# Reordered front of an eight-core attention and feed-forward kernel: setup rows, first norm, table load and first maxima

## What was changed

- GpSimd makes the centred rows and the position and ones rows (iota, memset) before it waits for the identity, and the decay parts after the first selection copy and not after the third.
- The identity is loaded alone, ahead of all the attention matrices; before, it came with one of them. The small feed-forward constants move from the front to the first weight load, and `rope` and `qkscale` are issued behind the four transfers of the centred rows.
- The first norm (centring, square, variance, logarithm, root, scale) runs in two halves of 256 columns, with 2 warming matmuls in the middle for 3. VectorE scales behind `wrapped`, no longer ahead of it.
- ScalarE loads the log/exp table behind its copies of the selected operands and not between the first two of its casts of parts.
- For the first two pieces of maxima ScalarE issues one of the two transfers itself, right behind its copy to `mT`; SyncE issues the other.
- The positions in the tables are made anew on a scale 20 times finer. Most keep their order; layer 0's loads, all of layer 1's loads (now together behind the first `cross`) and the making of `f_rot` (`tables`) move.

```diff
@@ -83,6 +83,7 @@
 PV_BANK, MISC_BANK = 6, 7
+MAX_BY_TWO = 2
@@ -117,37 +118,39 @@
...
- 'load0': (5822, 5912, 6002, 6710, 8674, 8796),
- 'load1': (13390, 13480, 13570, 13692, 13782, 18050),
- 'tables': (4492, 6328, 9848, 10806),
- 'warm': (3933, 4165, 4325, 5157)}
...
+ 'load0': (99080, 155400, 157200, 175080, 176880, 179320),
+ 'load1': (245761, 245762, 245763, 245764, 245765, 245766),
+ 'tables': (91120, 108200, 264680, 360480),
+ 'warm': (79940, 84620, 87780, 104620)}
...
@@ -608,7 +611,8 @@
         def ln_place(n, share=0):
 
             if n == LN_ATT:
-                return slice(0, TOK), ps[:, 0, :], ps[:, 1, :]
+                cols = slice(HALF * share, HALF * share + HALF)
+                return cols, ps[:, share, 0:HALF], ps[:, 2 + share, 0:HALF]
             if n < LN_LAYER:
                 bank = ps[:, TAIL_LN[n - LN_FFN], :]
                 return half_cols(n - LN_FFN), bank[:, 0:HALF], bank[:, HALF:TOK]
@@ -625,6 +629,13 @@
             for slot in (n for n in range(len(Q_PARTS)) if (Q_PARTS, K_PARTS)[side][n] == p3):
                 queue.dma_start((qP, kP)[side][slot:P:SLOTS, :, :], part[:, side, p3, :]).then_inc(a_packed, 16)
 
+        def max_rows(queue, i, par):
+
+            phase, first, n = MAX_PIECES[i]
+            queue.dma_start((qS if first < PICKED else qP)[extra_rows(par, EXTRA_Q, MAX_DIM), first:first + n,
+                                                           phase_cols(phase)],
+                            mT[3 * n * par:3 * n * (par + 1), i % 2, :]).then_inc(a_max_in[i], 16)
+
         def extra_rows(par, slot, dim):
 
             top = WIN * par + SLOTS * dim + slot
@@ -655,8 +666,8 @@
         def _(sp):
             sp.dma_start(xT[:], d["x"]).then_inc(x_in, 16)
             sp.dma_start(center, d["center"]).then_inc(front_in, 16)
-            sp.dma_start(mats[:, 6:8], d["mats"][:, 5:7]).then_inc(ident_in, 16)
-            sp.dma_start(mats[:, 1:6], d["mats"][:, 0:5]).then_inc(mats_in, 16)
+            sp.dma_start(ident, d["mats"][:, 6]).then_inc(ident_in, 16)
+            sp.dma_start(mats[:, 1:7], d["mats"][:, 0:6]).then_inc(mats_in, 16)
             for par in range(2):
                 sp.dma_start(causal_in[rows_of(par)],
                              d["masks"][:, 0:2, :].rearrange("(h r) s q -> r h s q", h=2)).then_inc(causal_loaded, 16)
@@ -667,6 +678,9 @@
             full = (HID // P) * P
 
             def load_weights(l, n, done):
+                if l == 0 and n == 0:
+                    for dst, name in ((b2[:], "b2"), (ln_gb[:], "ln_gb"), (b1[:], "b1")):
+                        sp.dma_start(dst, d[name]).then_inc(done, 16)
                 if n == 0:
                     sp.dma_start(wqkv[l][:, 0:2 * CH * P], d["wqkv"][l, :, 0:2 * CH * P]).then_inc(done, 16)
                 if n == 1:
@@ -681,16 +695,13 @@
                 if n == 5:
                     sp.dma_start(w2[l][0:HID - full, HID // P, :], d["w2"][l, full:HID]).then_inc(done, 16)
 
-            for dst, name in ((b2[:], "b2"), (ln_gb[:], "ln_gb"), (b1[:], "b1")):
-                sp.dma_start(dst, d[name]).then_inc(layer_in, 16)
-            sp.dma_start(rope[:], d["rope"]).then_inc(rope_in, 16)
-            sp.dma_start(qkscale[:], d["qkscale"]).then_inc(rope_in, 16)
-
             sp.wait_ge(a_filled, 2)
             sp.wait_ge(dec_filled, 2)
             for par in range(2):
                 sp.dma_start(qP[extra_rows(par, EXTRA_Q, 0), :, :], centred).then_inc(a_packed, 16)
                 sp.dma_start(kP[extra_rows(par, EXTRA_K, 0), :, :], centred).then_inc(a_packed, 16)
+            sp.dma_start(rope[:], d["rope"]).then_inc(rope_in, 16)
+            sp.dma_start(qkscale[:], d["qkscale"]).then_inc(rope_in, 16)
             sp.wait_ge(dec_filled, 4)
             for side, dst, slot in ((0, kP, EXTRA_Q), (1, qP, EXTRA_K)):
                 for par in range(2):
@@ -705,12 +716,9 @@
             pack(sp, 1, 2)
             def max_in(i):
 
-                phase, first, n = MAX_PIECES[i]
                 sp.wait_ge(a_maxT_sb, i + 1)
-                for par in range(2):
-                    sp.dma_start((qS if first < PICKED else qP)[extra_rows(par, EXTRA_Q, MAX_DIM), first:first + n,
-                                                                phase_cols(phase)],
-                                 mT[3 * n * par:3 * n * (par + 1), i % 2, :]).then_inc(a_max_in[i], 16)
+                for par in range(1 if i < MAX_BY_TWO else 2):
+                    max_rows(sp, i, par)
 
             def cross_v(j):
 
@@ -755,6 +763,14 @@
             pool.memset(eps[:, 1:2], 0.5 * NORM2_SHIFT * 0.6931471805599453).then_inc(fills, 1)
             pool.memset(pick[:], 0.0).then_inc(picks_made, 1)
             pool.memset(pick_dec[:], 0.0).then_inc(picks_made, 1)
+            pool.iota(centred, pattern=[[1, TOK]], base=-HALF, channel_multiplier=0,
+                      allow_small_or_imprecise_dtypes=True).then_inc(dec_filled, 1)
+            pool.wait_ge(dec_filled, 1)
+            pool.iota(dec_rows[ONES_ROW:POS_ROW + 1, :], pattern=[[1, TOK]], base=-HALF, channel_multiplier=0,
+                      allow_small_or_imprecise_dtypes=True).then_inc(dec_filled, 1)
+            pool.wait_ge(dec_filled, 2)
+            pool.memset(dec_rows[ONES_ROW:ONES_ROW + 1, :], 1.0).then_inc(dec_filled, 1)
+            pool.wait_ge(dec_filled, 3)
             pool.wait_ge(picks_made, 2)
             pool.wait_ge(ident_in, 16)
             heads = pick_dec[ONES_ROW:POS_ROW + 1].rearrange("p s n (a d z) -> p s n a d z", a=2, z=SLOTS)
@@ -763,14 +779,6 @@
                 source = ident[ONES_ROW:POS_ROW + 1, row:row + 1].unsqueeze(2).unsqueeze(3)
                 pool.tensor_copy(into, source.broadcast_to([2, PICKED, 2, 3])).then_inc(picks_made, 1)
             pool.wait_ge(picks_made, 5)
-            pool.iota(centred, pattern=[[1, TOK]], base=-HALF, channel_multiplier=0,
-                      allow_small_or_imprecise_dtypes=True).then_inc(dec_filled, 1)
-            pool.wait_ge(dec_filled, 1)
-            pool.iota(dec_rows[ONES_ROW:POS_ROW + 1, :], pattern=[[1, TOK]], base=-HALF, channel_multiplier=0,
-                      allow_small_or_imprecise_dtypes=True).then_inc(dec_filled, 1)
-            pool.wait_ge(dec_filled, 2)
-            pool.memset(dec_rows[ONES_ROW:ONES_ROW + 1, :], 1.0).then_inc(dec_filled, 1)
-            pool.wait_ge(dec_filled, 3)
 
             def decay_coefficients():
 
@@ -801,7 +809,7 @@
                 into = pick[:, side, p3].rearrange("p n (b z) -> p n b z", z=SLOTS)[:, :, :, slots]
                 source = by_pair.unsqueeze(3).broadcast_to([P, PICKED, P // SLOTS, into.shape[3]])
                 pool.tensor_copy(into, source).then_inc(picks_made, 1)
-                if side == 0 and slots == slice(5, 6):
+                if side == 0 and slots == slice(0, 3):
                     decay_parts()
             for side, slot, top in ((0, EXTRA_K, DEC_ROWS // 2), (1, EXTRA_Q, 0)):
                 for pair in range(PICKED):
@@ -875,13 +883,19 @@
                 act.wait_ge(ln_cent[n], share + 1)
                 act.activation(sq[:, cols], cent, ACT.Square).then_inc(ln_sq[n], 1)
 
-            def ln_rsqrt(n, share=0):
-
+            def ln_logarithm(n, share=0):
                 cols, _, var = ln_place(n, share)
                 act.wait_ge(ln_var[n], share + 1)
                 act.activation(rstd[:, cols], var, ACT.Ln, bias=eps[:, 0:1]).then_inc(ln_log[n], 1)
+
+            def ln_root(n, share=0):
+                cols, _, _ = ln_place(n, share)
                 act.wait_ge(ln_log[n], share + 1)
                 act.activation(rstd[:, cols], rstd[:, cols], ACT.Exp, scale=-0.5).then_inc(ln_rstd[n], 1)
+
+            def ln_rsqrt(n, share=0):
+                ln_logarithm(n, share)
+                ln_root(n, share)
 
             act.dma_start(angle_in[:, 0:3], d["angle"][:, TOK:TOK + 3]).then_inc(angle_loaded, 16)
             act.dma_start(angle_in[:, 3:5], d["angle"][:, 0:2]).then_inc(angle_loaded, 16)
@@ -889,11 +903,15 @@
             act.preload_act_table_set(LOG_EXP)
             act.wait_ge(angle_loaded, 32)
             act.activation(gate[:, 0:1], angle_in[:, 0:1], ACT.Exp, scale=-1.0).then_inc(gate_exp, 1)
-            ln_square(LN_ATT)
+            for share in range(2):
+                ln_square(LN_ATT, share)
             act.wait_ge(dec_loaded, 16)
             act.activation(dec[:, 0:2], dec_in[:, 0:2], ACT.Exp, scale=-1.0).then_inc(gate_exp, 1)
             act.wait_ge(fills, 2)
-            ln_rsqrt(LN_ATT)
+            for share in range(2):
+                ln_logarithm(LN_ATT, share)
+            for share in range(2):
+                ln_root(LN_ATT, share)
 
             act.wait_ge(angle_steps, 6)
             act.activation(a_sin, theta[:, 3, :], ACT.Sin, scale=angle_in[:, 1:2]).then_inc(angle_sin, 1)
@@ -906,8 +924,7 @@
 
             act.wait_ge(a_rot, 1)
             act.copy(part[:, 0, 0, :], rot[:, 0, :]).then_inc(a_hi, 1)
```

(158 more changed lines are left out.)

23 lines of the change are left out of this document (added), and 6 rows, old and new, of the table ATT.

## What the kernel has to compute

```python
def _layernorm(x, axis=-1, eps=1e-05):
    m = jnp.mean(x, axis=axis, keepdims=True)
    v = jnp.var(x, axis=axis, keepdims=True)
    return (x - m) / jnp.sqrt(v + eps)
...
        q_rot = _rotate(q, cos, sin)
        k_rot = _rotate(k, cos, sin)
        scores = jnp.einsum('bhqd,bhkd->bhqk', q_rot, k_rot) / jnp.float32(math.sqrt(dh))
        decay_bias = -(d_mat[None, :, :] / xi[:, None, None]) * e_g[:, None, None]
        scores = scores + decay_bias[None]
        scores = jnp.where(causal[None, None], scores, jnp.float32(-jnp.inf))
        attn = jax.nn.softmax(scores, axis=-1)
        out = jnp.einsum('bhqk,bhkd->bhqd', attn, v)
...
    x = x + _L0_attn_ref(_layernorm(x, axis=-1), L0_attn_Wqkv, L0_attn_Wo, L0_attn_log_xi, L0_attn_pi_gate_logit, L0_attn_e_gate_logit)
    x = x + _L0_ffn_ref(_layernorm(x, axis=-1), L0_ffn_wqkv, L0_ffn_q_scale, L0_ffn_k_scale, L0_ffn_wo, L0_ffn_ln_g, L0_ffn_ln_b, L0_ffn_w1, L0_ffn_b1, L0_ffn_w2, L0_ffn_b2)
```

## Baseline

| | us |
|---|---|
| time, median of 3 runs (lowest to highest) | 168.68 (167.82 to 169.0) |
| time of the profiled execution | 168.85 |
| its span, slowest core (all cores) | 166.8 (165.1 to 166.8) |
| PE busy | 155.6 (93%) |
| DVE busy | 129.7 (78%) |
| ACT busy | 110.9 (66%) |
| POOL busy | 56.3 (34%) |

### One profiled run, no edit

One profiled execution on the slowest core, in us unless ns is written; L12 is line 12 of the kernel. 1 busy time (PEld: TensorE's weight loads), 2 busy tenths in 40 slices (PEclk: granted clock), 3 DMA queues, 4 the chain that ended last, 5 costly groups with the idle time before them and its releaser, 6 DMA issues.

```text
span 166.7 us, 4744 instructions; the slowest of 8 cores (165.1 to 166.8 us)
## 1 busy us (share of the span) xinstructions
PE 155.6 (93%) x1822; PEld 104.3 (63%) x1822; DVE 129.7 (78%) x290; ACT 110.9 (66%) x230; POOL 56.3 (34%) x123
## 2 busy tenths in 40 slices
PE   7989997899999999999999799999999999998993
PEld 7565565556655444676564576657775677777882
DVE  6559795977896688767699696997968997996183
ACT  3287920588768799877456966567697567975490
POOL 6499453170115549300049200357000394000000
PEclk9999999999999999999999999999999999999999
DMA  4850554172010004183000400003100004001001
GB/s 93 187 169 31 138 143 118 20 245 87 0 47 5 1 1 101 31 244 127 4 0 2 107 5 0 0 6 84 48 0 0 4 0 96 6 0 24 12 4 32
DMA packets 8174, 9.24 MB, mean 55 GB/s; under 512 B 1678, under 2 KB 6488, under 8 KB 8152
## 3 DMA queue, kind: packets, MB, share of 16 engines
q1 hardware_dynamic: 7592, 8.87, 19.9%
q10 hardware_dynamic: 560, 0.07, 0.3%
HBM read 4.99 MB, written 0.26 MB: 32 GB/s over the span
## 4 chain that ended last, share of the span: by engine, by line
PE 62%; DVE 12%; ACT 9%; SPq 5%; issue 4%; DMA 4%; POOL 2%; DVEq 0%; POOLq 0%
PE ps L1626 9%; PE ps L1301 9%; PE ps L1468 6%; PE ps L1528 4%; PE ps L1558 4%; SPq L626 4%; PE ps L1594 4%; PE ps L1441 3%; PE ps L1583 3%; PE ps L1640 3%; DMA mats<-in_mats 3%; PE ps L1307 2%; PE ps L1675 2%; PE ps L1392 2%; DVE negm L1142 2%
## 5 line engine op out<-in xcount | busy, mean ns | idle before, releaser
L853 POOL TENSOR_TENSOR work<-work 128x512 f32<-128x512 f32 x16 | 20.3, 1273 | 51.1 <-DVE work L1262 32.4
L963 ACT ACTIVATE pT<-ps 128x384 f32<-128x384 f32 (+1 forms) x48 | 22.8, 522 | 8.6 <-PE ps L1450 5.8
L1301 PE MATMUL ps<-mats,work 128*128 128x128 f32 x160 | 24.1, 280 | 0.6 <-DVE work L1180 0.2
L1147 DVE TENSOR_REDUCE negm<-ps 128x1 f32<-128x384 f32 (+3 forms) x40 | 20.3, 564 | 4.0 <-PE ps L1398 3.9
L1301 PEld LDWEIGHTS ps<-mats,work 128*128 128x128 f32 x160 | 17.7, 141 | 9.1 <-issue 3.9
L1000 ACT ACTIVATE work<-ps 128x512 f32<-128x512 f32 x16 | 9.5, 596 | 6.6 <-PE ps L1626 6.3
L1318 PE MATMUL ps<-mean_w 128*128 128x128 f32 x78 | 12.7, 311 | 1.0 <-POOL mean_w L751 1.0
L1245 DVE TENSOR_REDUCE ss<-work 128x8 f32<-128x512 f32 x16 | 10.9, 680 | 3.4 <-ACT work L1000 3.2
L1318 PEld LDWEIGHTS ps<-mean_w 128*128 128x128 f32 x78 | 11.5, 221 | 2.9 <-issue 1.5
L1278 DVE TENSOR_REDUCE nm<-ps 128x4 f32<-128x512 f32 x16 | 10.9, 683 | 2.4 <-PE ps L1675 2.4
L1034 ACT COPY work<-ps 128x512 f32<-128x512 f32 x16 | 9.2, 585 | 5.2 <-PE ps L1301 5.1
(11 more groups left out here) (172 smaller groups left out, 356.4 us busy)
## 6 DMA issues: line engine op xcount, KB each, us to landing
v_cross<-v_own SPq DMA_DIRECT2D x6, 260.0 KB, 3.4
qkP<-part SPq DMA_DIRECT2D x12, 128.0 KB
rope<-in_rope SPq DMA_DIRECT2D x1, 512.0 KB, 4.9
wqkv<-in_wqkv SPq DMA_DIRECT2D x1, 512.0 KB
qkP<-in_wqkv SPq DMA_DIRECT2D x1, 512.0 KB
w<-in_w SPq DMA_DIRECT2D x1, 341.0 KB
qkP<-in_w SPq DMA_DIRECT2D x1, 341.0 KB
mats<-in_mats SPq DMA_DIRECT2D x1, 320.0 KB, 6.2
```

Source lines behind the costliest of these rows:

```text
L853: pool.tensor_tensor(r[:, u, :], t1[:, u % 2, :], t2[:, u % 2, :], ALU.add).then_inc(f_rope, 1)
L963: act.activation(pT[:, vg % 2, 2 * odd + par, col:col + width], ps[:, st_bank(m), 0:width], ACT.Exp).then_inc(a_exp, 1)
L1147: dve.tensor_reduce(negm[:, t, par, pair:pair + 1], bank[:, off:off + P * (t + 1)], AX.X, ALU.max, negate=True).then_inc(a_max, 1)
L1301: last = pe.transpose(bank[:, P * t:P * t + P], src(t), ident)
```

## Expected

The first 29 us was taken as bound by a chain through all engines, ending in SyncE's queue. Transposed scores 2.0 us earlier, most of it reaching the end, gave 168.7 - 2.0 = 166.7 us, range 165.5 to 168.2.

## Timing with the edit

The edit saved 1.0% of the run time.

The kernel after takes 166.63 us (median of 4 runs, 166.55 to 166.88); the kernel before took 168.53 us beside it (median of 4 runs). The ratio is 0.9895 with a 95% interval of 0.9875 to 0.9916, so the change makes the kernel 1.9 us faster. The slowest core of the profiled execution has a span of 164.7 us, where it was 166.8.

What follows compares the result with a forecast made beforehand.

Steps and rivals of the forecast that it cites:

- VectorE's wait goes, and the norm is scaled near 10 us: In the front: VectorE's 2.39 us wait for the decay coefficient goes, reciprocal done by about 7.6, xn there near 10.
- Projections at 10.5 us, everything up to the scores 1.0 us earlier: In the front: projections start near 10.5 instead of 11.42, 0.9 us earlier; the table load adds about 0.1.
- the start of the ten warming matmuls: Before the projections: ten warming matmuls, 2.39 us behind the variance, end last and so set the projections' start near 10.5.
- The table load behind the copies gives about 0.1 us: In the front: moving the table load behind the copies gives about 0.1 us more.
- Packs (the twelve copies of the bf16 parts that SyncE issues) from 14.7 to 23.7 us, starting with the first cast: On SyncE's queue: packs start with the first cast near 14.7 and, at 8.99 us, end near 23.7, not 26.08.
- The warming matmuls end last, just ahead of the first transposed scores: On TensorE: maxima in place by about 25.5, 1.83 us of warming until 26.6, transposed scores then, 2.0 us earlier.
- Most of it reaches the end: Behind the first transposed scores: TensorE and VectorE alternate without waiting on SyncE's queue, so most of 2.0 us reaches the end.
- The moved weight loads and tables lie where their engines idle: Behind the front: moved loads and tables fall in idle time; the opposing case was some 3 us of delay, for 169.8.

## Looking back

### Why the prediction was right

The forecast was 166.7 us, faster by over 1% as the likeliest case; 166.63 was measured, with a ratio of 0.9895 (0.9875 to 0.9916). Whether the gain is over 1% is not settled: the interval reaches to 0.84%, and on another chip the same kernel gained 0.5%. Main cause, shown from both sides: GpSimd makes its constant rows while it would otherwise wait for the identity, and forms the decay parts right after the first selection copy, with the identity loaded alone. So VectorE's wait of 2.39 us for the decay coefficient goes, and the decay rows, which start SyncE's chain of issues up to the first maxima, go out 2.4 us earlier. The kernel before with this part alone took 167.59 us, 0.9936 of its time (0.9904 to 0.9968), beside 167.5 us, 0.9948 (0.9924 to 0.9973), for the whole change on the same chip. The whole change without this part took 169.46 us, 1.0049 of the time of before (1.0018 to 1.0081). The three pieces of this part (the order of GpSimd's rows, the earlier place of the decay parts, the identity's own transfer) were not run one by one. The traces say this much. With the identity there at 6.15 to 6.33 us in a repeat of the kernel after, the decay rows went out at 11.59 to 11.70 us, and at 11.19 to 11.52 on the cores where it was there by 5.76; in the kernel before, with the identity at 6.37, they went out at 13.67. So for the same landing 2 us are won, and an earlier landing adds at most half a microsecond. Most of the 2 us is the order of the rows: from the start of the casts that wait for the identity to the reciprocal it takes 1.35 us in that repeat and 3.09 in the kernel before (6.37 to 9.46).

Point by point:

- **VectorE's wait goes, and the norm is scaled near 10 us: right.** The reciprocal that had waited 2.39 us for GpSimd runs at 7.69 us without a wait (7.6 forecast), and xn is complete at 9.57 us. With the part put back the wait was 2.25 us.
- **Projections at 10.5 us, everything up to the scores 1.0 us earlier: right in mechanism, too small.** Projections start at 9.91 us and the first scores at 18.77, 1.5 and 1.7 us earlier. The mis-sized term is the start of the ten warming matmuls in front of the projections: I took it from the old trace (8.15 us), but it is at 7.68 in the kernel after. Most of that is the halves: in the median over the cores they start at 7.95 us before, at 7.25 after and at 7.7 with the norm whole again. They still take 2.39 us (the profile's ends of matmuls are modelled, so 7.68 + 2.39 lies a little behind the start of the projections). The halves are worth 0.6 us at the projections: with the norm whole they started at 10.2 us in the median over the cores instead of 9.6.
- **The table load behind the copies gives about 0.1 us: right.** The first cast of parts came 1.58 us earlier, the one behind the old place of the load 1.71 us earlier, so 0.13 us is its share.
- **Packs (the twelve copies of the bf16 parts that SyncE issues) from 14.7 to 23.7 us, starting with the first cast: right in number, wrong in what starts them.** They run from 14.71 to 23.76, but what let them start is the last of the four issues of decay rows (11.70 to 14.66), since the first cast was done at 13.97. So it was in the kernel before, where the cast was done at 15.55:

```profile
14.13 2.92 SPq L698 DMA_DIRECT2D qkP<-work  x4
17.09 1.23 SPq L626 DMA_DIRECT2D qkP<-part  x2
```

  SyncE's queue is a chain of issues, and GpSimd's decay parts start it: the decay rows go out 2.43 us earlier and the packs 2.38.
- **The warming matmuls end last, just ahead of the first transposed scores: right.** The data are there on seven of eight cores (one waits 0.25 us), and on the slowest the scores start at 26.10 without a wait, 2.5 us earlier and not 2.0, which is the front's missed half microsecond.
- **Most of it reaches the end: right, with an unforeseen loss of 0.3 to 0.4.** From those scores to the end it takes 138.65 us in the median over the cores, 138.3 before. Parts of it can be placed. These are the first and last start of the feed-forward projections, layer by layer, in the slowest core before and after:

```profile
L1626 PE MATMUL ps<-wqkv,hT x16: 592/592/697, 55.4 to 87.8; 128*128 128x512 f32 x16
L1626 PE MATMUL ps<-qkP,hT x16: 592/592/697, 102.9 to 134.2; 128*128 128x512 f32 x16
```

```profile
L1651 PE MATMUL ps<-wqkv,hT x16: 592/592/697, 53.0 to 85.8; 128*128 128x512 f32 x16
L1651 PE MATMUL ps<-qkP,hT x16: 592/594/697, 100.2 to 132.0; 128*128 128x512 f32 x16
```

  From layer to layer it is 47.5 us before and 47.2 after; from the second layer's start to the end 63.9 (166.8 - 102.9) and 64.5 (164.7 - 100.2). So 0.3 us is won in the first layer and 0.6 lost in the second (0.5 in the median over the cores). It is the new tables that do both: with the old tables and the small constants at the front, in the same new front, the medians are those of before, 47.5 us and 64.1 (before: 47.5 and 64.0). That kernel took 166.84 us, 0.9887 of the time of before (0.9854 to 0.9919), so the new tables carry nothing of the gain. Which step of the second layer costs it was not tried.
- **The moved weight loads and tables lie where their engines idle: not wrong for the loads, but the step was treated too lightly.** The new tables as a whole give back the half microsecond of the second layer. With the old positions of the loads and the small constants issued among them the same front took 172.3 us: a load issued 1.6 us ahead of the fourth piece's maxima kept TensorE waiting 2.81 us on the slowest core (0.6 to 2.6 on the others), and its granted clock there was 0.50 for the next 5 us. With 3.1 us between them the time was 166.84 us.
- **Not seen at all: the cores.** I argued on the slowest core, and on that core the identity had landed latest of all (6.70 us, beside 5.57 on the core with the earliest scores). The median core gains 1.6 us at the first transposed scores (27.3 to 25.7), the slowest 2.5. GpSimd now fills that wait with its own rows, and the issue of the decay rows shows it: it was spread over 1.4 us between the cores (12.76 to 14.13) and is spread over 0.5 in the repeat on another chip (11.19 to 11.70), for about the same spread of landings. The spans came within 0.6 us of each other in the profiled execution (164.1 to 164.7), where they had been 1.7 us apart; in the repeat they were 1.4 us apart, so how much of this reaches the spans is not settled.

The two errors of size, half a microsecond too little in front and 0.4 us of loss behind, cancelled; that the number was met so closely is luck in that respect.

The second queue for the maxima is small where it acts: with both transfers on SyncE the first transposed scores still came at 25.7 us in the median. It does keep SyncE ahead of its weight loads, though: without it a load went out 0.47 us ahead of the third piece's maxima and one core at full clock waited 1.40 us for them. That run took 168.61 us, but many of its cores had a reduced clock, so the part's worth in time is known only roughly: its cores at full clock had a median span of 165.3 us, where the kernel after had 164.4 and 164.75 on two other chips. The same holds for the halves of the norm (168.52 us, and 165.0 at full clock).

The Trainium skill's page "DMA: Bandwidth & Descriptors", section "Issuing engines are not separate DMA queues", says that issuing from several engines saves only the issuing time, which is usually small beside the transfer. The first half agrees with the start of the scores here, which is the same 25.7 us with one issuing engine or two. The issuing time is not small in this kernel, as the twelve packs take 9.05 us of SyncE to issue, 0.75 us each, and the first maxima are issued behind them; what a pack's own transfer takes stands in no row here.

### What to carry to other kernels

In a front where several engines wait on each other, put what needs no input in front of the first wait on a transfer: here that, with the identity sent alone and the decay parts made earlier, was worth the whole gain, and it makes the start of what follows depend less on when the transfer lands on each core, which counts when the slowest is timed. Work out a gain from the row that will end last after the change, with its own start moved by the change too. When a small latency-critical transfer shares a queue with bulk loads, look at how long before it the nearest bulk load is issued each time the front is shifted.

### What the runs showed of the hardware

- A small SBUF transfer behind bulk loads lands late: two transfers of maxima issued 1.60 us behind the first of 1 MB of weight loads held TensorE until 39.10 us on the slowest core, 5.8 us after the issue at 33.32 (waits of 0.6 to 2.8 us on the eight cores); issued 3.10 us behind it they cost at most 0.3 us on any core.
- On that core TensorE's idle of 2.81 us was followed by a stretch of 5 us at a granted clock of 0.50, in which it was busy throughout. Of the 5.0 us that the core needs more behind its first transposed scores than the median of the kernel after (143.64 and 138.65), 2.2 come on top of the wait itself. A wait of 1.8 us was followed by a clock of 0.88 from 40 to 45 us on one core and of 1.00 on another.
- In some executions pairs of cores had a mean clock of 0.983. On one such core no idle stands ahead of the fall: TensorE was busy throughout from 12 to 24 us, and the clock was 0.91 from 14 to 16 us and 0.81 from 16 to 30, while another core of the same die stood at 1.00.
- A table load costs 1.28 us and no more here: one ran from 8.98 to 10.26 us, right behind the last root (8.26 + 0.71), and the next activation started at 10.28. The Trainium skill's page "ScalarE: Activation LUTs", section "What ACT_TABLE_LOAD costs", gives about 1283 ns for the load and adds about 1380 ns of drain for each switch of set. The load agrees; no drain of that length is to be seen in this trace.
